# Splitting the 53-row stores and running the weights one column further ahead, in the sampling stage of a four-layer image network

## What was changed

Each store of four columns leaves as three transfers per image instead of two: 48 rows, 5 rows and 3 rows. Hats, sums, eviction and the write of the sheets run one column further ahead of the products; the read of the bands stays one column ahead. The waits for the stores and the loads of the residual come later in the chunk.

```diff
+STORES = ((SHIFT, SHIFT + 48, 0), (SHIFT + 48, SIDE, 48), (0, SHIFT, SIDE - SHIFT))
...
                 for b in range(2):
-                    for y0, y1, r0 in ((SHIFT, SIDE, 0), (0, SHIFT, SIDE - SHIFT)):
+                    for y0, y1, r0 in STORES:
                         dst = ov[(n // CHUNKS) * 2 + b, r0:r0 + y1 - y0, bass.ds(c0, w)]
                         sp.dma_start(dst, src[b * SIDE + y0:b * SIDE + y1]).then_inc(stored[a], 16)
...
             def body(n, h):                                    # SyncE
                 for j in range(COLS):
                     g = n * COLS + j
-                    ahead = near(n, j, 1)
+                    ahead = near(n, j, 2)
                     if ahead:
                         spread_out(*ahead)
+                    ahead = near(n, j, 1)
                     later = not (isinstance(n, int) and n == 0)
                     if later and j == 0:
                         store(n - 1, 0)
-                    if later and j == 1:
-                        sp.wait_ge(stored[0], n * 64)
+                    if later and j == 3:
+                        sp.wait_ge(stored[0], n * len(STORES) * 32)
                         load_x(n, 0)
                     if later and j == 5:
                         store(n - 1, 1)
-                    if later and j == 6:
-                        sp.wait_ge(stored[1], n * 64)
+                    if later and j == 7:
+                        sp.wait_ge(stored[1], n * len(STORES) * 32)
                         load_x(n, 1)
                     if ahead:
                         fold_back(*ahead)
...
             spread_out(0, 0)
+            spread_out(1, 1)
             fold_back(0, 0)
...
-                    ahead = near(n, j, 2)                      # GpSimd
+                    ahead = near(n, j, 3)
                     if ahead:
                         build(*ahead)
...
-                        at = near(n, j, 2)                     # VectorE
+                        at = near(n, j, 3)
                         if at:
                             add_tap(*at, k)
...
-                    do(peak, 3)
-                    do(centre, 3)
+                    do(peak, 4)
+                    do(centre, 4)
...
-                    do(sum_up, 3)
+                    do(sum_up, 4)
-                    do(invert, 3)
+                    do(invert, 4)
-                    do(divide, 3)
+                    do(divide, 4)
-                    do(weigh, 3)
+                    do(weigh, 4)
...
-                    for step, d in ((exp, 3), (weigh, 3), (load_om, 5), (take, 0), (evict, 2)):   # ScalarE
+                    for step, d in ((exp, 4), (weigh, 4), (load_om, 6), (take, 0), (evict, 3)):
```

More of the change, by code:

```diff
@@ L774, in _ @@
                 sp.dma_start(dst, src).then_inc(w_ready, 16)
-            for g in range(5):
+            for g in range(6):
                 load_om(g, g)
@@ L784, in _ @@
                 store(NCH - 1, a)
-                sp.wait_ge(stored[a], NCH * 64)
+                sp.wait_ge(stored[a], NCH * len(STORES) * 32)
         @block.gpsimd
@@ L921, in approve @@
                 pool.sem_inc(approved, 1)
-            for g in range(2):
+            for g in range(3):
                 build(g, g)
@@ L1060, in body @@
                     tap(8)
-            for g in range(3):
+            for g in range(4):
                 for step in (peak, centre, sum_up, invert, divide, weigh):
                     step(g, g)
-            for g in range(2):
+            for g in range(3):
                 for k in range(TAPS):
```

## What the kernel has to compute

```python
# x (4, 56, 56, 256), G=16 groups of GC=16 channels, K=9 taps
px = gx + dx + off[..., 0]
py = gy + dy + off[..., 1]
x0, y0 = floor(px), floor(py)
for cx, cy in ((x0, y0), (x0 + 1, y0), (x0, y0 + 1), (x0 + 1, y0 + 1)):
    wgt = (1 - abs(px - cx)) * (1 - abs(py - cy))
    acc += (wgt * valid)[..., None] * x_at(cx, cy)
out = (acc * softmax_mask).sum(taps)          # then y @ w_out + b_out
x = x + gamma1 * layer_norm(y)                # ends the stage
```

## Baseline

| | before |
|---|---|
| timed runs, median | 7435.2 us (7433.31 to 7435.92) |
| profiled execution, its own time | 7442.63 us |
| span of the profile | 7441.0 us |
| busy in the span: PE, DVE, ACT, POOL | 5384.7, 4685.3, 3111.1, 2067.7 us |
| PE waiting for the bands in the sampling | 730.3 us, 94 times |
| ACT waiting for the products (yT) | 687.2 us, 111 times |
| POOL waiting for the masked hats | 492.5 us, 110 times |
| DVE busy, 1500 to 1600 us | 76.52 us |

### Its profile

The page is one execution under the profiler, slowest core; times in us unless marked ns, Lnnn a source line. Parts: engine busy times, 40 slices in busy tenths (PEclk is TensorE's granted clock), DMA queues, the critical chain, the costliest instruction groups (busy, mean ns, idle before and its releaser), DMA issues. The chain is left out here.

```text
span 7441.0 us, 179712 instructions
## 1 busy us (share of the span) xinstructions
PE 5384.7 (72%) x66770; PEld 4298.9 (58%) x66770; DVE 4685.3 (63%) x9867; ACT 3111.1 (42%) x6093; POOL 2067.7 (28%) x1846
## 2 busy tenths in 40 slices
PE   5773454454555757777779978466888888887999
PEld 3442343343443434444469976345777777776999
DVE  4776877777774755555556653135666666765666
ACT  2333444343441235555522222015666666663222
POOL 2545766666662311010111110001111111111111
PEclk7886777777777989999989998688999999998999
DMA  4223444444442210000011112641000000001111
GB/s 99 78 86 99 137 140 139 141 141 136 140 141 82 92 36 26 22 26 22 22 42 42 44 41 43 122 86 43 15 15 16 15 15 16 16 15 35 41 43 37
DMA packets 415951, 473.29 MB, mean 64 GB/s; under 512 B 233236, under 2 KB 370617, under 8 KB 405067
## 3 DMA queue, kind: packets, MB, share of 16 engines
q1 hardware_dynamic: 381835, 429.08, 21.5%
q10 hardware_dynamic: 33536, 36.98, 1.7%
HBM read 297.07 MB, written 181.69 MB: 64 GB/s over the span
## 5 line engine op out<-in xcount | busy, mean ns | idle before, releaser
L1189 PE MATMUL sa_y_ps<-sa_band,sa_v 64*32 64x112 f32 x25088 | 669.8, 370 | 835.4 <-DMA sa_band<-sheets 730.3
L810 POOL TENSOR_TENSOR sa_part<-sa_hat,sa_hatm 112x400 f32<-112x400 f32 x1008 | 1055.4, 1084 | 492.5 <-DVE sa_hatm L972 492.5
L1189 PEld LDWEIGHTS sa_y_ps<-sa_band,sa_v 64*32 64x32 f32 x25088 | 560.1, 126 | 939.7 <-issue 924.9
L1578 ACT ACTIVATE m_hT<-m_hp,m_b 128x448 f32<-128x448 f32 x504 | 320.4, 636 | 752.0 <-PE m_hp L102 539.6
L983 DVE TENSOR_TENSOR sa_wt_ps<-sa_wt_ps,sa_part 112x400 f32<-112x400 f32 x1008 | 581.2, 577 | 74.8 <-ACT sa_wt_ps L1114 49.0
L100 PE MATMUL m_yp<-m_w_high,m_h_high 128*112 128x256 f32 x1792 | 506.1, 282 | 0.0
L101 PE MATMUL m_yp<-m_w_low,m_h_high 128*112 128x256 f32 x1792 | 502.0, 280 | 0.0
L102 PE MATMUL m_yp<-m_w_high,m_h_low 128*112 128x256 f32 x1792 | 501.9, 280 | 0.0
L100 PE MATMUL sp_g_ps<-sp_x_high,sp_wq_high 128*128 128x260 f32 x1176 | 403.9, 343 | 122.0 <-ACT sp_kB L2966 107.4
L2809 POOL TENSOR_TENSOR sp_rstd<-sp_mv,sp_half 128x1 f32<-128x1 f32 x98 | 54.0, 551 | 1294.5 <-DVE sp_mv L2859 1294.5
L2966 ACT ACTIVATE sp_kB<-sp_g_ps,sp_bq 32x260 f32<-32x260 f32 x784 | 366.7, 468 | 31.5 <-PE sp_g_ps L102 24.0
(11 more groups left out here) (249 smaller groups left out, 14440.2 us busy)
## 6 DMA issues: line engine op xcount, KB each, us to landing
sa_band<-sheets SPq DMA_DIRECT2D x448, 154.0 KB, 3.2
sheets<-sa_wt SPq DMA_DIRECT2D x224, 171.5 KB
sa_band<-sheets SPq DMA_DIRECT2D x224, 112.0 KB, 3.0
m_xt<-one SPq DMA_DIRECT2D x56, 448.0 KB
two<-m_yo SPq DMA_DIRECT2D x56, 448.0 KB
sa_band<-sheets SPq DMA_DIRECT2D x224, 98.0 KB, 3.1
om<-fr_oms SPq DMA_DIRECT2D x14, 1512.0 KB, 6.9
sa_om<-om ACTq DMA_DIRECT2D x107, 189.0 KB, 5.4
```

The costliest lines, as they stand in the source:

```text
L810: pool.tensor_tensor(part[:, two, k].rearrange("p s (t g) -> p s t g", g=GROUPS), gx.to_broadcast(shape), gy.to_broadcast(shape), ALU.mult ...
L1189: ins = pe.matmul(to[:, c], v_sb[rows, (q + dx) % RING, group * GC:(group + 2) * GC], band[rows, q % 2, :, at:at + 2].rearrange("p y g -> ...
L1578: nc.scalar.activation(hT[:, c], hp[:, (k * HC + c) % 4, 0:MT], ACT.Gelu, bias=b1_sb[:, c:c + 1]).then_inc(h_ready, 1)
```

## Forecast, written ahead of the run

The prediction took VectorE to set the sampling stage's pace, disturbed by the stores: 112 x 12.25 = 1372 us instead of 1593, 221 us less, about 12 us given back by fill and drain; 7435 - 209 = 7226 us, range 7175 to 7310.

## Timing with the edit

Run time went down by 3.3%.

| | before | after |
|---|---|---|
| timed runs, median | 7435.56 us (7433.31 to 7439.13) | 7188.76 us (7186.07 to 7193.59) |
| ratio after / before | | 0.9668, 95% interval 0.9652 to 0.9685 |
| span of the profile | 7441.0 us | 7192.0 us |
| PE waiting for the bands | 730.3 us, 94 times | 504.1 us, 94 times |
| ACT waiting for the products (yT) | 687.2 us, 111 times | 212.5 us, 111 times |

A forecast was written before the change was run, and what follows sets the result against it.

The forecast's parts named there:

- The store on one DMA engine: Sampling stage: the 53-row, 212 KB store lies on one engine; splitting it should remove most of 16 us of waiting.
- The bands queue behind it: Sampling stage: band packets of that engine queue behind the store; PE begins the column only after 16.04 us of waiting.
- VectorE sets the pace of a column, 12.0 us plus 0.25 for what gets through: Sampling stage: 112 columns at 12.25 us take 1372 us instead of 1593, 221 us less.
- Fill and drain, forecast as 12 us more: Start and end of the sampling stage's pipeline: longer fill and drain give back about 12 us.
- The run-ahead as slack that absorbs what is left: Sampling stage: sheets written one column ahead give the products some 3 us more slack, absorbing what is left of the stores.

## Afterwards

### Why the prediction was right, and which steps of it were not

A band is the weights of one column as TensorE reads them, loaded back from a sheet in DRAM; bands, sheets and stores all went through SyncE's queue.

The prediction was 7226 us (7175 to 7310); the kernel took 7188.76 us. **The main cause is the split of the 53-row stores.** With the stores split into 48, 5 and 3 rows and nothing else changed, the kernel took 7184.46 us, 0.9650 (0.9631 to 0.9668) of the kernel before; the whole change gives 0.9668 (0.9652 to 0.9685). With the run-ahead and the later waits but whole stores it took 7450.01 us, 1.0012 (1.0002 to 1.0021).

- **The store on one DMA engine: right.** The prediction read this from DMA traffic of about 20 GB/s between the store and the products. In full, that traffic comes in two runs, one on each side of the bands, which move at 183 to 333 GB/s in between: 15 shares in 16 of them pass at once. In the second run SyncE's packets took 6.4% of the 16 engines' time, one sixteenth being 6.25%. Moving one row from the large piece to the small one (47 and 6 rows) brought 211 us of the 247 back, while 52 and 1 rows kept the gain at 7193.12 us. The Trainium skill, "DMA: Bandwidth & Descriptors", section "Why a DMA increments its semaphore by 16 and not by 1", states that the number of engines is the largest up to 16 that divides the slowest dimension of both sides, which gives 1 for 53 and 47, 16 for 48 and 13 for 52. The semaphore updates in the traces agree with these numbers (6, 26, 13 and 20 for each image's store, the small pieces included), and so do the four times.
- **The bands queue behind it: right.** They landed up to 13.5 us after their issue before, 5.8 us after the change. The trace before shows the one engine at work: of the 128 semaphore updates of the eight band loads issued from 1561.96 to 1566.58 us, 120 had come by 1569.0 us, and the last eight, one for each load, came from 1575.9 to 1578.6 us, right behind the store's last at 1575.7. All 26 columns of bands that were in flight with a store landed 2.5 to 3.2 us after its end; of the 46 loads of offsets and masks and the 32 columns of pixels that ScalarE's queue had in flight then, none did. With the whole stores issued by ScalarE it turns round: all 26 loads of offsets and masks and all 24 columns of pixels in its queue landed after the store's end, and none of the 26 columns of sheet writes in SyncE's queue. So the order within the issuer's queue makes a transfer wait for the store's end. Sharing the engine costs the other queue less, but it costs: those sheet writes took 11.2 us instead of 3.4 (medians). The same page of the Trainium skill, section "Issuing engines are not separate DMA queues", says that DMAs interleave on the same engines whoever starts them, and that a second issuer saves only issuing time. The first half agrees, by those 11.2 us. The second leaves out what is seen here: beside a long transfer on one engine, the other queue's traffic landed before that transfer's end and its own queue's after it.
- **VectorE sets the pace of a column, 12.0 us plus 0.25 for what gets through: right.** The measured step is 12.24 us, and VectorE is busy 1213.72 of the 1300 us from 700 to 2000 us, 93%. The forecast for this term was 221 us, the measured gain 223.3 us by VectorE's steps.
- **Fill and drain, forecast as 12 us more: mis-sized, and of the wrong sign.** From the last masked hats to the next stage it takes 56.7 us instead of 79.0, 22.3 us less. I counted only the extra column of the pipeline and forgot that the stores also sit in the drain: the last transfer was issued at 2302.8 us and the next stage began at 2322.5 us, 19.7 us later; with the whole change that took 3.1 us (2076.4 to 2079.5). Counted so, this term accounts for 34 of the 37 us by which the forecast was too high (12 + 22.3). The forecast's own 1593 us, however, ran from the first to the last start of the products. That stretch fell from 1592.9 to 1350.6 us, 242.3 us less, not 221. Ahead of it the extra column did cost 13.6 us (72.4 instead of 58.8), close to the 12, and behind it 17.4 us went (15.9 instead of 33.3). Either way the drain without the whole stores is what the forecast had left out, and fill and drain together got shorter, not longer.
- **The run-ahead as slack that absorbs what is left: wrong.** With whole stores it absorbed nothing (7450.01 against 7441.49 us), because the piece that came late, the band, is still read one column ahead, and with only two sheets the write of the further column waits for that same band: SyncE's queue stood 293.5 us in 52 waits there. With the split it has nothing to absorb: 12.23 us a column without it, 12.24 with it. What it costs is a longer drain, 56.7 against 49.7 us in one profile each. Whether the timed kernels differ by these 7 us is not settled: the intervals of the two ratios overlap.
- **The moved waits.** Alone they gave 0.9991 (0.9981 to 1.0000): SyncE's 168.5 us at the store's semaphore became 147 us more at the landing of the sheets (368.6 against 221.4). A wait that the profile puts down to a store is not always worth removing: the next transfer in the queue was held by the same thing.

### What to carry to other kernels

A transfer whose rows cannot be dealt out, as 53 or 47 here, shows as a stretch of low DMA traffic after its issue, late landings of whatever the same queue issues next, and a long hold of the issuer. Cut it so that the large piece divides well (48 + 5 and 52 + 1 served, 47 + 6 did not; these are the only cuts tried) before building slack around it, and look for the same transfer in the drain as well. Moving it to another queue is no cure: what shares that queue then waits for its end, and the first queue's transfers are slowed too. Run-ahead helps only if it covers the object that comes late: ask which buffer's landing ends the wait, and how far ahead that one is read.

### What the runs showed of the hardware that I had not expected

- With a store on one engine in flight the traffic fell to some 23 to 29 GB/s, and not only the data was held: the issuer's sequencer stood 7.3 to 7.5 us on four such issues (two of 53 rows, two of 3), 3.0 us on the six of the split store. On ScalarE this stops its arithmetic, 6.57 us ahead of the next activation.
- Moving the slow store to the second queue made the kernel 134 us slower: SyncE's wait for the store (26 waits, 525.4 us) took over and held up the issue of the bands.
- A transfer of 16 shares that meets a transfer of one engine loses only the share on that engine: 15 of the 16 updates of a mask load in the store's own queue came within 2.5 us of its issue at 1641.86 us, the last one after 12.0 us, 0.4 us behind the store's (stores issued by ScalarE).
